# Order of the input transposes, layer-norm sums and gating in the shared-key attention passes

## The edit

On SyncE's queue the four reads of `pre_xt` move from behind the key transfers to ahead of them, in passes 7 to 13. In the passes of the second attention the layer-norm sums of the inputs two passes on move from unit 0 to unit 10 of the preceding pass (unit 14 of pass 7), and GpSimd normalises them at the end of that pass, ahead of its last residual add. The gating of the feed-forward moves from unit 11 to the next pass, behind its first two masks.

```diff
@@ stack(n), second attention, SyncE
                 write_turned(n - 1)
+                read_turned(n - 1)
                 sp.wait_ge(parts_done[KP], n + 1)
@@ for n in range(JOBS), SyncE
                     stack(n + 1)
-                    read_turned(n)
+                    if kind_of(n + 1) == "A":
+                        read_turned(n)
@@ for n in range(JOBS), GpSimd
-                if n and n + 2 < JOBS:
+                if 0 < n < B:
                     next_inputs(n)
...
                 if n == 0:
                     next_inputs(n)
+                if n + 1 >= B and n + 3 < JOBS:
+                    next_inputs(n + 1)
                 if n:
                     add_gated(n)
@@ job_a(n), VectorE
+                    if u == 14 and nxt == "B":
+                        pre_sums(n + 1)
+                        ln_variance("pre", n + 4)
                     if u == 15:
                         gate_ffn(n)
@@ job_b(n), VectorE
                     diagonal(n, u, 0)
-                    if u == 0 and pre:
-                        pre_sums(n)
...
                     diagonal(n, u, 1)
-                    if u == 0 and pre:
-                        ln_variance("pre", n + 3)
+                    if u == 0 and n > B:
+                        gate_ffn(n - 1)
...
                     if u == 10:
                         scale_o(n, 0)
-                    if u == 11:
-                        gate_ffn(n)
+                        if n + 3 < JOBS:
+                            pre_sums(n + 1)
+                            ln_variance("pre", n + 4)
+                if final:
+                    gate_ffn(n)
```

## The computation

```python
x = x + attn_a(layernorm(x))      # 16 heads of 8, keys and values of each head, decayed scores
x = x + ffn(layernorm(x))         # r * (relu(k)**2 @ W_v), r and k from a mix of x and x shifted by a token
# attn_b: one key head and one value head of 8 features shared by 16 query heads
q = rope((x @ wq.T).reshape(b, s, 16, 8)); k = rope(x @ wk); v = x @ wv
scores = where(causal, -inf, q @ k.T / sqrt(8)); out = softmax(scores) @ v @ wo.T
x = x + attn_b(layernorm(x))
x = x + ffn(layernorm(x))
```

## Baseline

| what | value |
|---|---|
| median of 3 runs | 532.88 us (530.51 to 532.96) |
| the profiled execution | 531.96 us, its span 530.2 us |
| busy over the span: PE, ACT, DVE, POOL | 91%, 80%, 73%, 60% |
| granted TensorE clock, mean | 0.988 |
| one pass of the second attention, 404.8 to 431.0 us | 26.20 us; PE busy 23.47, ACT 20.75, DVE 19.51, POOL 17.93 |
| the pass ahead of it, 378.6 to 404.8 us | 26.20 us; PE busy 24.00, ACT 20.04, DVE 19.07, POOL 16.96 |

### Its profile

The page is one execution under the profiler, slowest core; times in us unless marked ns, Lnnn a source line. Parts: engine busy times, 40 slices in busy tenths (PEclk is TensorE's granted clock), DMA queues, the critical chain, the costliest instruction groups (busy, mean ns, idle before and its releaser), DMA issues.

```text
span 530.2 us, 11554 instructions
## 1 busy us (share of the span) xinstructions
PE 483.2 (91%) x4423; PEld 189.1 (36%) x4423; DVE 387.8 (73%) x1072; ACT 422.9 (80%) x488; POOL 315.5 (60%) x365
## 2 busy tenths in 40 slices
PE   9789999989999999899999988998898889889895
PEld 7522233323333233233322333333333333334344
DVE  3557787887768878877787686868686868676676
ACT  3389998989989889898898887878687867767852
POOL 5654565785666747856574476767675757363311
PEclk9899999999999999999999999999899999999999
DMA  6832032230231312403301111121212121210000
GB/s 254 251 115 74 30 125 46 81 108 14 101 100 52 123 26 85 117 1 120 80 34 39 21 62 32 61 52 62 51 61 52 61 52 61 53 42 22 11 21 23
DMA packets 62778, 36.81 MB, mean 69 GB/s; under 512 B 33120, under 2 KB 59904, under 8 KB 62592
## 3 DMA queue, kind: packets, MB, share of 16 engines
q1 hardware_dynamic: 61328, 34.98, 21.7%
q10 hardware_dynamic: 1392, 1.05, 0.6%
HBM read 9.40 MB, written 5.64 MB: 28 GB/s over the span
## 4 chain that ended last, share of the span: by engine, by line
PE 46%; DVE 15%; POOL 10%; ACT 10%; SPq 7%; DMA 7%; issue 4%; ACTq 1%; DVEq 0%; POOLq 0%
PE o_bank L1012 18%; ACT probs L806 9%; POOL post_normed L545 5%; PE scores L952 4%; PE scores L955 4%; DMA pre_xt<-turned_dram 4%; PE aux_bank L896 3%; PE aux_bank L917 3%; DVE scores L1127 3%; SPq L611 2%; SPq L617 2%; SPq L586 2%; DMA keys_dram<-key_parts 2%; PE aux_bank L925 2%; PE aux_bank L922 2%
## 5 line engine op out<-in xcount | busy, mean ns | idle before, releaser
L806 ACT ACTIVATE probs<-scores 128x1024 f32<-128x1024 f32 (+1 forms) x448 | 404.6, 967 | 83.5 <-DVE scores L1127 67.1
L1127 DVE TENSOR_TENSOR scores<-scores,pack_fold 128x256 f32<-128x256 f32 x256 | 106.2, 426 | 54.9 <-PE scores L955 52.8
L1012 PE MATMUL o_bank<-probs,v_heads 128*32 128x512 f32 x1024 | 136.4, 604 | 4.3 <-DVE o_blocks L1214 4.3
L1012 PE MATMUL o_bank<-probs,v_shared 128*32 128x512 f32 (+3 forms) x1024 | 89.5, 445 | 0.0
L955 PE MATMUL scores<-stack 32*128 32x256 f16 (+3 forms) x512 | 66.4, 298 | 3.2 <-DMA stack<-parts 2.7
L968 PE MATMUL scores<-stack 32*128 32x256 f16 (+3 forms) x512 | 44.9, 305 | 13.4 <-ACT probs L806 12.3
L1127 DVE TENSOR_TENSOR scores<-scores,pack_rest 128x256 f32<-128x256 f32 x128 | 50.5, 422 | 9.0 <-PE scores L968 8.1
L952 PEld LDWEIGHTS scores<-stack 32*128 32x128 f16 x384 | 16.4, 91 | 103.4 <-ACT probs L806 91.4
L689 POOL TENSOR_TENSOR residual<-gated,residual 128x512 f32<-128x512 f32 x15 | 19.3, 1287 | 55.7 <-DVE gated L1266 55.7
L952 PE MATMUL scores<-stack 32*128 32x256 f16 (+2 forms) x384 | 47.8, 278 | 3.1 <-ACT probs L806 2.8
L545 POOL TENSOR_SCALAR pre_normed<-residual,pre_moments,pre_rstd 128x128 f32<-128x128 f32 x60 | 48.1, 812 | 2.6 <-POOL pre_rstd L670 2.5
(11 more groups left out here) (163 smaller groups left out, 661.0 us busy)
## 6 DMA issues: line engine op xcount, KB each, us to landing
stack<-parts SPq DMA_DIRECT2D x154, 128.0 KB, 2.1
turned_dram<-blocks_turned SPq DMA_DIRECT2D x13, 256.0 KB, 2.2
pre_xt<-turned_dram SPq DMA_DIRECT2D x52, 64.0 KB, 2.6
pack_rest<-pack_rest_dram SPq DMA_DIRECT2D x1, 1821.0 KB, 10.1
out_dram<-residual SPq DMA_DIRECT2D x7, 256.0 KB, 2.3
stack<-keys_dram SPq DMA_DIRECT2D x32, 32.0 KB
stack<-parts ACTq DMA_DIRECT2D x6, 128.0 KB, 2.6
pack_fold<-pack_fold_dram SPq DMA_DIRECT2D x1, 576.0 KB, 6.0
```

The lines of the kernel that those rows point to most:

```text
L806: act.activation(dst, src, ACT.Exp, scale=scale / (LIFT * LIFT)).then_inc(exp_done, 1)
L1012: last = pe.matmul(o_bank[32 * j:32 * j + 32, q0:S], v, probs[:, g % 4, j, col:col + S - q0], start=first, stop=final and kt == 3)
L1127: dve.tensor_tensor(blocks, blocks, table_ap(table, 2), op).then_inc(diag_done, 1)
```

## Forecast, written ahead of the run

It took TensorE's idle time, some 2.5 us a pass, as all that could be regained: 1.4 us gained less 0.5 for keys leaves 0.9 in some six passes, 5.4 us; 532.9 - 5.4 = 527.5 us, between 521.5 and 533.5.

## On the chip

Slower: a run takes 1.2% more time than it did.

The change made the kernel slower: 537.17 us (median of 20 runs, 534.0 to 542.58) against 531.76 us (20 runs) for the kernel before; ratio 1.0116, 95% interval 1.0095 to 1.0138. That is about 6 us by the ratio, 5.4 by the medians; the ratio leaves out one slow run of the change (542.58 us). The profiled execution took 536.24 us, its span 534.4 us, at a mean granted TensorE clock of 0.990 (0.988 before), so between these two executions the clock is not the difference.

What follows compares the result with a forecast made beforehand.

Steps and rivals of the forecast that it cites:

- Where the gain may come from: Second attention: no work is removed, so only TensorE's idle time, some 2.5 us a pass, can be regained, part at pass start.
- The gain, 0.67 us for the inputs plus 0.71 us for the score slot, some 1.4 us a pass: Pass start: early reads end the query projection's 0.67 us wait; moved sums and gating end most of TensorE's 0.71 us wait.
- The 0.71 us term: Pass start: TensorE's 0.71 us wait for a free slot, counted as gained once gating and layer-norm sums move away.
- Some 2 us to land: SyncE's queue: store issued at 391.50, some 2 us to land, 2.65 us of read issues; reads end near 396.4, keys ready 396.28.
- 0.5 us a pass for late keys: Key transfers: 0.5 us a pass charged for keys that start late or share the DMA engines with the reads.
- The keys have no slack: Key read-back: keys are read back just in time; TensorE already waits 0.9 us in all for them.
- The sums and the normalising fit into idle time at the end of a pass: End of a pass: VectorE has idle time for the sums and GpSimd for the normalising; no cost charged.
- The other side: Pass starts: reads delay keys 2 us in six passes, 12 us lost against 8.4 gained, 536.5 us; slower by over 0.5%: 0.12.

## Afterwards

### Why the prediction was wrong

The main cause of the slowdown: on SyncE's queue the reads of the inputs, and above all the wait for the store ahead of them to land, stand in front of the key transfers, and the next pass starts when the keys have landed. With this queue order alone the kernel measured 1.0141 of the time before, and a pass without a stretch at half clock took 27.06 to 27.75 us in place of 26.11 to 26.55; with it undone and the rest of the change kept, 1.0048, and TensorE's wait for the keys fell from 8.0 to 1.1 us. The second cause is a VectorE multiply, the scaling of the attention output (`o_tok`), which now runs beside a GpSimd multiply that starts earlier: 0.8 us a pass, and 0.7% of the time where the queue order was undone. The two do not add: the whole change measured 1.0116. Part of the ratios with early reads also goes with a lower mean clock (0.985 to 0.990 against 0.993 to 0.996 in the others), and why it was lower stays open.

Point by point:

- **Where the gain may come from.** The prediction held that only TensorE's idle time can be regained, and that the pass start has some. This was right: from pass start to query projection took 3.85 us before and 3.02 us after.
- **The gain, 0.67 us for the inputs plus 0.71 us for the score slot, some 1.4 us a pass.** It measured 0.83 us in the passes compared (the one from 404.55 us before, the one from 381.31 us after), and 0.55 to 0.83 over all passes at full clock (3.57 to 3.85 us before, 3.02 or 3.03 after). The two waits do not add: the slot's wait ends before the query projection, and as long as the inputs land late, their landing sets that projection's time. With the queue part alone, sums and gating where they were, the same stretch was 3.02 us as well; with sums and gating moved and the queue as before, it was 3.81 us, 0.04 less than before. The 0.71 us term showed no gain of its own.
- **"Some 2 us to land" for the store of the turned inputs, and from it 0.5 us a pass for late keys.** This is the step that failed: the wait for the landed store was sized too short, and the keys were charged 0.5 us where the stretch from the output projection to the first key store grew by 1.06 us. The page's median over all passes is 2.2 us. In the second attention the store takes longer, and the trace of the kernel before already had it. The store's line there, 297 to 480 us:

```profile
L573 SPq DMA_DIRECT2D turned_dram<-blocks_turned x6: 322/333/527, 311.1 to 446.1; - x6
...
DMA to landing us min/median/max: 3.3/3.5/4.0
```

and in the kernel after, over the same stretch:

```profile
L573 SPq DMA_DIRECT2D turned_dram<-blocks_turned x6: 323/332/332, 310.4 to 450.7; - x6
...
DMA to landing us min/median/max: 2.7/3.2/3.6
```

  Before, nothing on the path waited for that landing; the change put the queue, and the keys behind it, on it. In the pass that was used for the sum the store was issued at 391.50 and the keys were ready at 396.28 us. That very store took 4.0 us to land before the change; with the 3.3 us that the matching store took in the kernel after, the reads end near 397.5 and the keys start 1.2 us late. The kernel after shows 1.34 us (ready at 399.27, started at 400.61). The Trainium skill, DMA: Bandwidth & Descriptors, section Anatomy of one DMA — SWDGE (gpsimd) path, fits 2.0 us plus the bytes over 436 GB/s to a transfer, which makes an estimate of 2.6 us for these 256 KB; that fit is for another issuing path, and the runs here show 3.2 and 3.5 us as medians.

- **The keys have no slack.** The prediction said so (0.9 us of waits in all), and it held nearly in full: where the keys started 1.34 us late, TensorE waited 1.18 us for them. Moving the reads behind the key stores, ahead of the read-back, delayed the read-back by 1.63 us; the stretch from the key stores to the next pass grew from 8.27 to 9.75 us, and the kernel took 1.0145 of the time before.
- **The sums and the normalising fit into idle time at the end of a pass.** On VectorE and GpSimd they do, but the prediction never asked what the freed GpSimd would do at the start of the next pass, and put this cost at nothing. Before, its normalising (3.14 us) held it until VectorE was at `o_tok` or past it in four of the seven pass starts from 297 to 470 us; now it starts the query's rotation at once, and in all seven `o_tok` runs beside it, 1.19 us in place of 0.43. The kernel before already showed the collision, in the very pass from which the prediction's rows came:

```profile
383.96 1.10 POOL L709 TENSOR_TENSOR rest<-folded,pack_rest 128x512 f32<-128x512 f32 x1
384.14 1.20 DVE L1224 TENSOR_TENSOR o_tok<-o_blocks,inv_sum 128x256 f32<-128x256 f32 x1
```

  The stretch from query to output projection grew from 4.18 to 4.97 us. With the queue part undone, making GpSimd wait until `o_tok` was written brought it back to 4.18 us and the kernel from 1.0048 to 0.9974 of the time before.
- **The other side as the prediction had it,** keys held up by 2 us in each of six passes, 536.5 us, named the right mechanism for the keys. That it also nearly met the time is luck: it held the keys up by 2 us where the trace has 1.34, took 1.4 us a pass as gained where 0.83 was, and left out `o_tok`.

Per pass the forecast was -1.4 (start) and +0.5 (keys), together -0.9 us. The passes compared give -0.83 (start), +0.79 (`o_tok`), +1.06 (up to the key stores) and -0.20 us (from there to the next pass), together +0.82 us. In this pass the gain and the cost of the queue order nearly cancel, -0.83 against +0.86 us, and `o_tok` makes the difference. Yet the two causes overlap: with the queue order alone a pass took 3.02 + 4.21 + 11.76 = 18.99 us to its first key store, with the whole change 19.30 and before 18.28. A quick `o_tok` alone brings the key stores forward by only 0.31 us there.

Whether moving the sums and the gating gains anything by itself stays open: with both costs taken away (queue undone, GpSimd waiting for `o_tok`) the kernel measured 0.9974, interval 0.9940 to 1.0008, and its two passes without a stretch at half clock took 26.49 and 26.61 us against 26.11 to 26.55 before. The 0.9965 (0.9942 to 0.9987) measured with the queue undone and `o_tok` scaled ahead of the query's reads may come from that order alone, which was not tried on the kernel before.

### What to carry to other kernels

A queue that waits in program order carries every wait placed on it to all that stands behind: before a transfer is moved forward, add the landing it waits for and its own issue time, read in the very stretch where it moves, and compare the sum with the slack of what it overtakes. Of two waits that stand ahead of the same step, only the one that ends last is a gain when it is taken away. An engine that is relieved starts its next work earlier: look whose port or turn it then meets, for taking that neighbour away can be worth more than the move.

### What the runs showed of the hardware

`o_tok`, a VectorE multiply of 128x256 with both inputs in SBUF, took 0.42 to 0.45 us alone and 1.19 to 1.20 us when it began just after GpSimd's 128x512 multiply (1.09 us from 387.04): started at 387.22, finished at 388.41, 0.28 us after GpSimd's ended at 388.13. All seven that took so long from 297 to 475 us in that trace ended 0.28 or 0.29 us after GpSimd's multiply. Those of the later unit began only 0.17 us before a GpSimd square of 1.04 us ended; they too ended 0.27 or 0.28 us after it, and took only 0.44 or 0.45 us (404.06 to 404.50, GpSimd's from 403.19 to 404.23). This looks like waiting for GpSimd's instruction to end, not like running slower. The 32x32 transpose that follows `o_tok` took 0.71 us with GpSimd's next instruction, an addition, beside it, no longer than elsewhere.

The Trainium skill, SBUF — State Buffer, section Who interferes with whom, says that a VectorE instruction with two SBUF inputs contends with a GpSimd instruction that reads SBUF, that the shared ports are an exclusive lock, and that issue order decides who blocks. By that rule, the trace agrees beside the multiply: 0.76 us lost, and none once GpSimd was made to start second. Beside GpSimd's normalising, which reads SBUF too, it does not in full. In the kernel before, `o_tok` began at 304.22, 0.04 us behind a normalising instruction (304.18), and took 0.43 us, while GpSimd's took 1.05 us in place of 0.80; at 357.13, 0.17 us behind one that ended at 357.76, `o_tok` took 0.55 us and ended first. GpSimd's times in a trace are rough, but neither case shows the 0.76 us.

The store of 256 KB to DRAM from SyncE's queue landed after 3.5 us (median of six, second attention, before), while the page's median over all thirteen was 2.2 us: the same transfer took over half as long again in one part of the kernel. The size does not explain it: in the kernel after, from 297 to 480 us, the output stores of 256 KB from the same queue landed after 2.3 us and the turned inputs after 3.2 us (medians). The cause stays open.
